# Message layers of a graph network: spread tiles in pairs over three double PSUM banks, and small products in two blocks a step

## The chip, the cores and the metric

The program runs on the eight cores of one Trainium2 chip. Each core does its share of the 128 graphs with the same instructions. The metric is the device time of the slowest core, in microseconds (us). The profile is that of the slowest core of one execution (core 7).

## What is computed

Four layers of a graph network run one behind the other over 128 graphs with 64 nodes and 128 features; behind each stands x = layernorm(x + layer(x)). The change touches layer 0 and the second half of layer 2, whose inner parts have the same form:

```python
# layer 0, twice:
m = relu(ai[:, :, None, :] + aj[:, None, :, :] + b1[l])     # every pair (i, j)
m = einsum('bijd,od->bijo', m, w2[l]) + b2[l]
h = h + (m * adj_mask[..., None]).sum(axis=2)
# layer 1: scores = relu(pre) @ A2_w; softmax over neighbours; relu(h_self + agg)
# layer 2: y = layernorm(relu(hi + hj + b1) @ W2 + b2); out = einsum('bij,bijh->bih', adj, y)
# layer 3: A_norm @ X @ W.T + b, relu
```

## The kernel before

A core works on 8 units, each a pair of graphs. A **step** s is one unit in one message layer: s = 0 to 7 and 8 to 15 are the two rounds of layer 0 (NEAR_L0 = 16), s = 16 to 23 are the second part of layer 2 (NEAR = 24). A step has eight **tiles**, k = 0 to 3 and b = 0, 1, each of 128 x 1024 values of pairs.

A tile passes through three engines. PE's **spread** (L343) copies rows of A from `spread` into a double PSUM bank by a product with a bf16 selection matrix, in two instructions. DVE's **form** (L487) takes the maximum of the tile and -C and writes it into `pairs`. PE's **weigh** (L357), once for the two tiles of one k, sums the pairs of each node into `sums_b` with weights of the adjacency. PSUM has the double banks wide[0], wide[1] and `side`, and the single banks `misc` and `sums_b`. A tile goes to wide[b], so spread n waits until form n-2 is done (`maxed`). In step 16 the tiles k < 3 all go through `side`, since layer 2's first part still uses the wide banks.

Around the tiles of a step PE has small products, all into `misc`: **project** (L316, L280) makes A and C of step s+2; **gather** (L372, L374) adds what C and the sums of step s-1 give, transposed, into R; **output** (L379) multiplies R of step s-2 with the second weight; **turn** (L303, only steps that make 8 to 15) transposes the unit's x for its second round. `near_pe(pe, s, k)` writes PE's order by hand, block by block: one block has a spread, a weigh two blocks behind, a spread, and then perhaps a small product: output in block 0, turn in block 1, project in 2, gather in 3.

ACT copies what PE leaves in `misc` and `sums_b`: the copy of R transposed, `near_copy_rt` (L452), of the output (L457), of the sums r (L445, four instructions), of the turned x (L415), of A and of C with either sign (L420, L424, L425), and `near_window` (L437), the weights for the weigh. All of it is in one hand-written order; an ACT instruction that waits holds all that stand behind it. POOL has the unit's remaining sums: base (L565, L569), join (L550), select (L522, L525) and split of A into three bf16 parts (L510 to L516), which SP then sends by DMA into `spread`. DVE has the forms and, from step 10 on, statistics for the normalization (L495, L632, L643).

At the end of layer 0, layer 1 (attention) begins: in steps 12 to 15 PE and ACT make its five linear maps through `side` (L672 on PE, `l1_lin_act` on ACT, q by L700), `l1_widen_q` (L710) copies q into wide[0], and DVE's attention forms (L740) start from there; POOL takes some of them (L751), ACT the relu of those (L756), PE the scores (L768). In layer 2's second part, step 18 holds the column sums of the adjacency weights on PE (`l2_sum_pe`, L1003), and step 22 the staging of layer 3: `l3_stage_act` (L1014, four activations on ACT), then `l3_gather` on PE (L1031) behind the gather of step 21.

Of the kernel before, what the change touches and what calls it, by code (L numbers as in the profile page):

```python
# [18 lines left out]
ALU = mybir.AluOpType  # L19
# [64 lines left out]
def pairs_slot(s, k):  # L84

    return (k + len(FORM_ORDER)) % 4 if s >= NEAR_L0 else k

# [40 lines left out]
def program(nc, out, x_nodes, x_feats, adj_cross, adj_diag, adj_nodes_d, adj_rows_d,  # L128
# [12 lines left out]
    with ctx:  # L141
# [57 lines left out]
        pool_tile = sb("pool_tile", [P, 2, TILE])  # L199
        squares = pool_tile[:, :, :].rearrange("p z (h c) -> p z h c", h=2)  # L200
# [46 lines left out]
                            "maxed weighted r_out selected rt_filled rt_out o_filled o_out fin x_new")  # L247
# [51 lines left out]
        def near_turn(pe, s):  # L299

            pe.wait_ge(near["x_new"], s - NU + 1)
            after(pe, near["o_out"], outs_copied(s - 3))
            nc.tensor.transpose(near_t, x[:, s % NU, :], ident[:, :]).then_inc(near["t_filled"], 1)  # L303

        def near_project(pe, s):
# [8 lines left out]
            after(pe, near["o_out"], outs_copied(s - 3))  # L314
# [4 lines left out]
        def near_in_side(s, k):  # L319

            return s == NEAR_L0 and k < 3

        def near_bank(s, k, b):
            return side if near_in_side(s, k) else wide[b]

        def near_spread(pe, s, k, b):

            n = 8 * s + 2 * k + b
            if k == 0 and b == 0:
# [9 lines left out]
            if (s, k) == (NEAR_L0, 3):  # L339
                pe.wait_ge(l2["squared"], 2 * NG * TILES - 1 + b)  # L340
            for h in range(2):
                of_half = slice(2 * RG * h, 2 * RG * h + 2 * RG)
                m = nc.tensor.matmul(near_bank(s, k, b)[:, h * CH:(h + 1) * CH], sel[of_half, b, :],  # L343
                                     spread[of_half, s % 2, k * CH:(k + 1) * CH], start=True, stop=True)
            m.then_inc(near["spreaded"], 1)

        def near_weigh(pe, s, k):

            pe.wait_ge(near["maxed"], 8 * s + 2 * k + 2)
# [11 lines left out]
        def near_gather(pe, s):  # L361
# [8 lines left out]
            blocks = near_blocks(s)  # L370
            for b in range(2):
                nc.tensor.matmul(near_p[:, b * N:(b + 1) * N], c_pos[:, s % 4, b, :], blocks[:, b * N:(b + 1) * N],  # L372
                                 start=(b == 0), stop=False)
            nc.tensor.matmul(near_p[:, 0:P], r_own[:, s % 2, :], ident[:, :], start=False, stop=True) \  # L374
                .then_inc(near["rt_filled"], 1)
# [6 lines left out]
        def near_pe(pe, s, k):  # L382
            first, last = (NEAR_L0, NEAR) if l2b(s) else (0, NEAR_L0)
            early = s == NEAR_L0
            if early and k == 3:
                near_spread(pe, s + 1, 0, 0)
            elif not early and (s, k) != (NEAR_L0 + 1, 0):
                near_spread(pe, s, k, 0)
            elif early and k == 2:
                near_spread(pe, s, 3, 0)  # L390
                l2_mean(pe, NG * TILES - 1)
                near_spread(pe, s, 3, 1)
# [4 lines left out]
            if not early:  # L397
                near_spread(pe, s, k, 1)
            if k == 0 and s - 2 >= first:
                near_output(pe, s - 2)  # L400
            if k == 1 and NU <= s + 2 < NEAR_L0:
                near_turn(pe, s + 2)
            if k == 2 and s + 2 < last:
                near_project(pe, s + 2)
            if k == 3 and s > first:
                if s == 1:
                    pe.wait_ge(loaded["ident"], 16)
                    pe.wait_ge(loaded["w1"], 16)
                near_gather(pe, s - 1)
# [7 lines left out]
        def near_copy_ac(act, s):  # L417
# [3 lines left out]
            after(act, near["maxed"], 8 * (s - 3))  # L421
# [38 lines left out]
        def near_act_out(act, s):  # L460
            if s - 2 >= (NEAR_L0 if l2b(s) else 0):
                near_copy_rt(act, s - 2)
                near_copy_o(act, s - 2)

# [3 lines left out]

        def near_act_in(act, s):
            last = NEAR if l2b(s) else NEAR_L0  # L470
            if NU <= s + 2 < NEAR_L0:
                near_copy_xt(act, s + 2)
# [4 lines left out]

# [1141 lines left out]
```

## Time and profile before

| | |
|---|---|
| median of three runs | 493.87 us (493.65 to 498.44) |
| profiled execution | 497.65 us |
| its span on the slowest core (7) | 495.9 us |
| spans of cores 0 to 7 | 491.6, 489.0, 492.5, 492.3, 492.4, 495.7, 490.3, 495.9 |
| mean granted TensorE clock, cores 0 to 7 | .985 .987 .981 .985 .977 .976 .985 .976 |
| busy: PE, DVE, ACT, POOL | 443.8 (89%), 408.2 (82%), 227.3 (46%), 195.4 (39%) |
| forms of the message layers (L487, DVE) | 186 instructions, 217.9 us |
| PE spread L343, weigh L357 | 73.5 us, 102.9 us |
| shares of the chain that ended last | PE 70%, DVE 10%, ACT 8%, POOL 5% |

The span is the time from the first to the last instruction of a core; the execution's own time holds some 1.8 us more. In the profile's rows a start and a busy time are given, then engine, line, operation, output and inputs by name. The message steps of layer 0 lie between about 28 and 173 us, attention to about 250, layer 2's first part to about 403, its second part to 478, layer 3 from there to the end.

### The profile page before, as it was taken

To read this page: it belongs to the slowest core of one execution; us is meant where nothing else is said; L and a number is where in the kernel's file an instruction comes from. 1 tells how busy PE (TensorE), PEld (TensorE's weight loads), DVE (VectorE), ACT (ScalarE), POOL (GpSimd) and SP (SyncE) were. 2 spreads that over 40 slices of the span, in tenths; PEclk is the share of its full clock that TensorE was granted. 3 is DMA by queue.
4 is the path that set the end of the run, shared out by engine and by line. 5 is a ranking of instruction groups with operands and counts; after the bars stand their busy time and mean duration, and the time that the engine had idled before them with its cause. 6 is when DMAs were issued, how large, how long until landed. Compare 5 with 4: busy or idle time off the path is not lost.

```text
span 495.9 us, 7233 instructions; the slowest of 8 cores (489.0 to 495.9 us)
## 1 busy us (share of the span) xinstructions
PE 443.8 (89%) x2666; PEld 159.9 (32%) x2666; DVE 408.2 (82%) x415; ACT 227.3 (46%) x422; POOL 195.4 (39%) x301
## 2 busy tenths in 40 slices
PE   2788999999998979789899989999999998999882
PEld 1222333333333223133233333333343323333332
DVE  5799999999999899769889473778555279999986
ACT  2024222332323438757576676766757532322323
POOL 2344786455455288949002000001004115556541
PEclk9999999999999999879899999999999999999995
DMA  3630000000000000000000000000000000000001
GB/s 98 194 122 10 9 11 16 9 9 14 12 11 9 0 1 1 1 0 2 0 1 1 1 0 0 0 1 0 1 1 8 9 0 14 11 10 11 9 0 42
DMA packets 12490, 8.06 MB, mean 16 GB/s; under 512 B 10272, under 2 KB 11296, under 8 KB 12456
## 3 DMA queue, kind: packets, MB, share of 16 engines
q1 hardware_dynamic: 11672, 6.20, 4.7%
q0 software_dynamic: 352, 1.08, 0.7%
q8 instruction: 21, 0.34, 0.3%
q10 hardware_dynamic: 432, 0.33, 0.3%
q14 instruction: 13, 0.11, 0.1%
HBM read 4.72 MB, written 0.52 MB: 11 GB/s over the span
## 4 chain that ended last, share of the span: by engine, by line
PE 70%; DVE 10%; ACT 8%; POOL 5%; issue 4%; DMA 2%; ACTq 0%; POOLq 0%; DVEq 0%
PE wide L954 20%; PE sums_b L357 17%; PE wide L343 8%; DVE pairs L487 6%; POOL pool_tile L751 4%; PE side L973 3%; PE sums_b L973 3%; ACT r_sb L445 3%; PE misc L280 2%; PE misc L372 2%; PE misc L379 2%; PE misc L316 2%; PE sums_b L768 2%; ACT pool_tile L961 2%; DVE pairs L919 1%
## 5 line engine op out<-in xcount | busy, mean ns | idle before, releaser
L487 DVE TENSOR_TENSOR pairs<-wide,c_neg 128x1024 f32<-128x1024 f32 x186 | 217.9, 1216 | 10.9 <-PE wide L343 7.1
L954 PE MATMUL wide<-pairs,w 128*128 128x512 f32 x256 | 123.4, 616 | 2.3 <-ACT pool_tile L961 2.3
L919 DVE TENSOR_TENSOR pairs<-p,q 128x2048 f32<-128x2048 f32 (+1 forms) x33 | 76.2, 2323 | 38.1 <-PE wide L954 27.1
L357 PE MATMUL sums_b<-pairs,windows 128*32 128x512 f32 x768 | 102.9, 608 | 4.9 <-ACT r_sb L445 3.9
L961 ACT ACTIVATE pool_tile<-wide,cols 128x1024 f32<-128x1024 f32 x64 | 70.9, 1114 | 40.8 <-PE wide L954 40.3
L343 PE MATMUL wide<-spread,sel 64*128 64x512 bf16 x372 | 73.5, 393 | 16.8 <-DVE pairs L487 10.9
L954 PEld LDWEIGHTS wide<-pairs,w 128*128 128x128 f32 x256 | 45.4, 191 | 71.6 <-issue 67.6
L343 PEld LDWEIGHTS wide<-spread,sel 64*128 64x128 bf16 x372 | 17.8, 93 | 113.7 <-DVE pairs L487 79.5
L510 POOL TENSOR_TENSOR a_full<-a_sb,rows 128x128 f32<-128x128 f32 x23 | 14.4, 626 | 87.6 <-ACT a_sb L420 87.5
L751 POOL TENSOR_TENSOR pool_tile<-p,q 128x2048 f32<-128x2048 f32 x11 | 39.7, 3622 | 9.1 <-PE sums_b L768 6.9
L740 DVE TENSOR_TENSOR pairs<-p,wide 128x2048 f32<-128x2048 f32 x19 | 42.3, 2276 | 0.0
L445 ACT ACTIVATE r_sb<-sums_b,block_of 128x128 f32<-128x128 f32 x92 | 26.3, 369 | 27.9 <-PE sums_b L357 27.9
L420 ACT COPY a_sb<-misc 128x128 f32<-128x128 f32 x24 | 6.4, 265 | 64.9 <-PE misc L280 52.9
L996 POOL TENSOR_TENSOR weights<-inv_rows,adj_rows 128x512 f32<-128x512 f32 x2 | 2.6, 1296 | 82.8 <-DVE inv_rows L990 82.8
L937 ACT ACTIVATE pairs<-pairs 128x2048 f32<-128x2048 f32 x16 | 30.4, 1903 | 2.5 <-DVE pairs L919 2.5
L522 POOL TENSOR_TENSOR r_half<-r_sb 128x256 f32<-128x256 f32 x23 | 16.9, 733 | 33.5 <-ACT r_sb L445 33.4
L357 PEld LDWEIGHTS sums_b<-pairs,windows 128*32 128x32 f32 x768 | 15.8, 108 | 28.5 <-issue 25.3
L756 ACT ACTIVATE pool_tile<-pool_tile 128x2048 f32<-128x2048 f32 x11 | 21.0, 1908 | 5.4 <-POOL pool_tile L751 5.3
L457 ACT COPY o_sb<-misc 128x128 f32<-128x128 f32 x22 | 5.9, 266 | 36.8 <-PE misc L379 36.8
L550 POOL TENSOR_TENSOR x<-f_sums,o_sb 128x128 f32<-128x128 f32 x22 | 10.0, 457 | 30.1 <-ACT o_sb L457 29.0
L452 ACT COPY rt_sb<-misc 128x128 f32<-128x128 f32 x24 | 6.3, 264 | 32.3 <-PE misc L374 32.2
L565 POOL TENSOR_SCALAR f_sums<-rows,node 128x128 f32<-128x128 f32 x32 | 19.1, 603 | 0.3
(197 smaller groups left out, 517.0 us busy)
## 6 DMA issues: line engine op xcount, KB each, us to landing
spread<-parts SPq DMA_DIRECT2D x142, 16.0 KB
w<-in_mats SPq DMA_DIRECT2D x1, 768.0 KB, 10.9
rows<-in_row_pack SPq DMA_DIRECT2D x1, 640.0 KB, 8.9
adj_rows<-in_adj_rows_d POOLq DMA_DIRECT2D x1, 512.0 KB, 5.4
adj_loops<-in_adj_diag POOLq DMA_DIRECT2D x1, 512.0 KB, 6.4
x<-in_x_nodes SPq DMA_DIRECT2D x1, 512.0 KB, 9.7
x_t<-in_x_feats SPq DMA_DIRECT2D x1, 384.0 KB, 7.6
adj_blocks<-in_adj_cross SPq DMA_DIRECT2D x1, 320.0 KB, 7.5
```

The source lines that it names most:

```text
L343: m = nc.tensor.matmul(near_bank(s, k, b)[:, h * CH:(h + 1) * CH], sel[of_half, b, :], spread[of_half, s % 2, k * CH:(k + 1) * CH], start= ...
L357: m = nc.tensor.matmul(near_sums[32 * q:32 * q + 32, :], windows[:, s % 4, q, 32 * k:32 * k + 32], pairs[:, pairs_slot(s, k), at * CH:(at ...
L445: m = nc.scalar.activation(r_sb[:, e, :], near_sums[:, e * D:(e + 1) * D], ACT.Copy, scale=block_of[:, e:e + 1])
L487: nc.vector.tensor_tensor(pairs[:, pairs_slot(s, k), b * 2 * CH:(b + 1) * 2 * CH].rearrange("p (h i d) -> p h i d", h=2, d=D), near_bank(s ...
L740: nc.vector.tensor_tensor(tile_out(forms[:, form_slot("l1", g, n), :]), a, c, ALU.max).then_inc(l1["formed"], 1)
L751: nc.gpsimd.tensor_tensor(tile_out(pool_tile[:, m % 2, :]), a, c, ALU.subtract).then_inc(l1["pooled"], 1)
L756: nc.scalar.activation(pool_tile[:, m % 2, :], pool_tile[:, m % 2, :], ACT.Relu).then_inc(l1["relued"], 1)
L919: nc.vector.tensor_tensor(out_of[:, rows_of], a[:, rows_of], c[:, rows_of], ALU.add) \
L937: nc.scalar.activation(slot, slot, ACT.Relu).then_inc(l2["relued"], 1)
L954: m = nc.tensor.matmul(wide[h][:, c * CH:(c + 1) * CH], w[:, W2C, :], forms[:, form_slot("l2", tile), (2 * h + c) * CH:(2 * h + c + 1) * C ...
L961: nc.scalar.activation(squares[:, tile % 2, h, :], wide[h][:, :], ACT.Square, bias=cols[:, C_B2C:C_B2C + 1]) \
L973: m = nc.tensor.matmul(scores[g][32 * q:32 * q + 32, :], window_mean[:, 31 - t:63 - t], squares[:, tile % 2, q // 2, (q % 2) * CH:(q % 2 + ...
```

## The change

- Steps 3 to 13 and 19 to 21 (`near_ring`) use three double banks, wide[0], wide[1] and `side`, each tile the one that was used longest ago. A spread then waits for the form three tiles back. The other steps keep two banks.
- In these steps PE's block is two spreads and then the weigh. Elsewhere it stays spread, weigh, spread.
- In all steps PE's small products stand in two blocks: project and output behind block 1, turn (for s+3 in place of s+2) and gather behind block 3. The gather's product with the identity comes first.
- ACT's order in a step becomes: copy r, copy o, copies of A and C, window, then copy rt of the step s-1 (before: of s-2, at the start of the step) and the copy of the turned x. What stands at a step's end for attention or layer 3 comes behind or between these.
- POOL's join stands behind the select.
- A path for forms on POOL and ACT is added (`near_by_pool` and what calls it); its condition holds for no step.
- The first spreads into `side`, and the first users of `side` afterwards, wait for each other.

```diff
+def near_ring(s):
+    return 3 <= s < NEAR_L0 - 2 or NEAR_L0 + 3 <= s < NEAR - 2
+def near_by_pool(s, k, b):
+    return (k, b) == (3, 1) and s < 0
...
+def near_banks():
+    last, banks = [-2, -1, -3], []
+    for n, (s, k, _) in enumerate(SPREADS):
+        usable = (2,) if near_in_side(s, k) else (0, 1, 2) if near_ring(s) else (0, 1)
+        bank = min(usable, key=lambda one: last[one])
+        banks.append((bank, last[bank]))
+        last[bank] = n
+    return banks
...
+            if before >= 0:
+                near_taken(pe, before)
             if near_in_side(s, k):
-                pe.wait_ge(near["maxed"], n)
                 pe.wait_ge(l2["lin_out"], 3 * NG)
                 pe.wait_ge(l2["std_out"], 1)
-            else:
-                after(pe, near["maxed"], n - 1)
...
+            elif bank == 2 and before < 0:
+                pe.wait_ge(b2c_out, 1)
+            elif bank == 2 and before < 8 * (NEAR_L0 + 1) <= n:
+                pe.wait_ge(l2["sum_out"], NG)
...
         def near_pe(pe, s, k):
...
+            if near_ring(s):
+                near_spread(pe, s, two)
             if k >= 2:
                 near_weigh(pe, s, k - 2)
             elif s > first:
                 near_weigh(pe, s - 1, k + 2)
-            if not early:
-                near_spread(pe, s, k, 1)
-            if k == 0 and s - 2 >= first:
+            if not early and not near_ring(s):
+                near_spread(pe, s, two)
+            if k == 1 and s + 2 < last:
+                near_project(pe, s + 2)
+            if k == 1 and s - 2 >= first:
                 near_output(pe, s - 2)
-            if k == 1 and NU <= s + 2 < NEAR_L0:
-                near_turn(pe, s + 2)
-            if k == 2 and s + 2 < last:
-                near_project(pe, s + 2)
             if k == 3 and s > first:
...
+                if NU <= s + 3 < NEAR_L0:
+                    near_turn(pe, s + 3)
                 near_gather(pe, s - 1)
...
+        def near_act_turn(act, s):
+            near_rectify(act, s)
+            if s - 1 >= (NEAR_L0 if l2b(s) else 0):
+                near_copy_rt(act, s - 1)
+            if NU <= s + 3 < NEAR_L0:
+                near_copy_xt(act, s + 3)
...
+                if s == NU + GU + 3:
+                    l1_lin_act(act, 0, 3)
+                near_act_turn(act, s)
+                if s == NU + GU + 2:
                     l1_lin_act(act, 0, 1)
                 if s == NU + GU + 3:
-                    l1_lin_act(act, 0, 3)
                     l1_lin_act(act, 0, 4)
             l1_widen_q(act)
-            near_copy_rt(act, NEAR_L0 - 2)
...
+                near_act_turn(act, s)
                 if s == NEAR_L0 + GU + 2:
                     l3_stage_act(act, 0)
-            near_copy_rt(act, NEAR - 2)
```

PE, a step of the first round (step 5): `wide` and `side` are the double banks, L343 and L408 the spread, L357 and L455 the weigh, L316 with L280 and L373 with L336 the project, L379 and L478 the output. Before:

```order
L343 MATMUL wide1<-spread,sel 128x512 x2
L379 MATMUL misc<-w,rt_sb 128x128
L343 MATMUL wide0<-spread,sel 128x512 x2
L357 MATMUL sums_b<-pairs,windows 32x512 x4
L343 MATMUL wide1<-spread,sel 128x512 x2
L343 MATMUL wide0<-spread,sel 128x512 x2
L357 MATMUL sums_b<-pairs,windows 32x512 x4
L343 MATMUL wide1<-spread,sel 128x512 x2
L316 MATMUL misc<-w,x0_t 128x128
L280 MATMUL misc<-w,x0_t 64x128 x4
```

and now:

```order
L408 MATMUL wide0<-spread,sel 128x512 x2
L408 MATMUL wide1<-spread,sel 128x512 x2
L455 MATMUL sums_b<-pairs,windows 32x512 x4
L408 MATMUL side<-spread,sel 128x512 x2
L408 MATMUL wide0<-spread,sel 128x512 x2
L455 MATMUL sums_b<-pairs,windows 32x512 x4
L373 MATMUL misc<-w,x0_t 128x128
L336 MATMUL misc<-w,x0_t 64x128 x4
L478 MATMUL misc<-w,rt_sb 128x128
```

The spreads stand in pairs and take the banks in turn; the output has moved from the block ahead to stand behind the project.

ACT, from step 15 into attention: `hn`, `p1`, `q1` are linear maps of attention, the copy of q1 into `wide0` is `l1_widen_q`. Before:

```order
L703 ACTIVATE hn<-side,cols 128x512
L445 ACTIVATE r_sb<-sums_b,block_of 128x128 x4
L703 ACTIVATE p1<-side,cols 128x512
L700 ACTIVATE q1<-side 128x512
L710 COPY wide0<-q1 128x512
L452 COPY rt_sb<-misc 128x128
```

and now:

```order
L816 ACTIVATE hn<-side,cols 128x512
L548 ACTIVATE r_sb<-sums_b,block_of 128x128 x4
L560 COPY o_sb<-misc 128x128
L816 ACTIVATE p1<-side,cols 128x512
L555 COPY rt_sb<-misc 128x128
L813 ACTIVATE q1<-side 128x512
L823 COPY wide0<-q1 128x512
```

The copy of R transposed of step 14 stood behind q and its wide copy, and stands ahead of both now.

ACT, from step 22 into step 23: `xs1` is what `l3_stage_act` writes. Before:

```order
L452 COPY rt_sb<-misc 128x128
L457 COPY o_sb<-misc 128x128
L445 ACTIVATE r_sb<-sums_b,block_of 128x128 x4
L1014 ACTIVATE xs1<-x,node 128x128 x4
L452 COPY rt_sb<-misc 128x128
```

and now:

```order
L548 ACTIVATE r_sb<-sums_b,block_of 128x128 x4
L560 COPY o_sb<-misc 128x128
L555 COPY rt_sb<-misc 128x128
L1128 ACTIVATE xs1<-x,node 128x128 x4
L1153 COPY s_t<-side 128x512
```

The copy of R transposed of step 21 stood behind the four staging activations, and stands ahead of them now.

## Rows read from the trace of the kernel before

**Rows 1.** Busy us (x instructions) of PE, PEld, DVE, ACT, POOL in stretches, PE clock, DMA, GB/s

```profile
45.15:151.32 106.17, 101.17 (x738) 36.13 (x740) 103.90 (x98) 30.46 (x116) 62.75 (x117) 1.00 0.05 12
173.10:244.00 70.90, 60.22 (x482) 21.41 (x478) 63.15 (x53) 43.52 (x51) 50.54 (x22) 0.90 0.00 1
```

**Rows 2.** Waits over the span: engine, line, released by: us, times, longest

```profile
PEld wide L343 <- DVE pairs L487: 79.5, 99, 1.8
```

**Rows 3.** Timeline of DVE: start, us, operation, count, idle before and releaser

```profile
29.87 9.13 DVE L487 TENSOR_TENSOR pairs<-wide,c_neg 128x1024 f32<-128x1024 f32 x8
...
151.03 0.37 DVE L632 BATCH_NORM_AGGREGATE mean_var<-halves 128x2 f32<-128x6 f32 x4
```

**Rows 4.** Timeline of PE in steps 9 and 10

```profile
104.14 0.49 PE L379 MATMUL misc<-w,rt_sb 128*128 128x128 f32 x2
104.56 0.39 PE L343 MATMUL wide<-spread,sel 64*128 64x512 bf16 x2
104.88 1.06 PE L357 MATMUL sums_b<-pairs,windows 128*32 128x512 f32 x8
105.88 0.39 PE L343 MATMUL wide<-spread,sel 64*128 64x512 bf16 x2
...
108.61 0.49 PE L316 MATMUL misc<-w,xt_near 128*128 128x128 f32 x2
...
109.62 0.39 PE L343 MATMUL wide<-spread,sel 64*128 64x512 bf16 x2
...
111.26 0.66 PE L372 MATMUL misc<-adj_blocks,c_pos 128*128 128x64 f32 x4
...
112.13 0.39 PE L343 MATMUL wide<-spread,sel 64*128 64x512 bf16 x2
```

**Rows 5.** Timeline of PE at the start of step 16, two spreads in a row

```profile
401.95 0.39 PE L343 MATMUL side<-spread,sel 64*128 64x512 bf16 x2
402.18 0.38 PE L343 MATMUL wide<-spread,sel 64*128 64x512 bf16 x2
```

**Rows 6.** Timeline of ACT, the copy out of `side` in step 2

```profile
44.82 0.16 ACT L1338 COPY cols<-side 128x1 f32<-128x1 f32 x1 [1.29 <-PE side L1463]
```

**Rows 7.** Timeline of all engines from layer 0 into attention

```profile
170.29 0.60 ACT L700 ACTIVATE q<-side 128x512 f32<-128x512 f32 x1 [2.00 <-PE side L672]
...
172.80 0.27 ACT L452 COPY rt_sb<-misc 128x128 f32<-128x128 f32 x1 [0.27 <-PE misc L374]
173.08 2.28 DVE L740 TENSOR_TENSOR pairs<-p,wide 128x2048 f32<-128x2048 f32 x1
...
194.75 3.62 POOL L751 TENSOR_TENSOR pool_tile<-p,q 128x2048 f32<-128x2048 f32 x1 [1.73 <-PE side L768]
```

**Rows 8.** Timeline of PE in step 18

```profile
422.67 1.05 PE L1003 MATMUL side<-ones,w_blocks 128*128 128x1 f32 x8
423.66 0.39 PE L343 MATMUL wide<-spread,sel 64*128 64x512 bf16 x2
```

**Rows 9.** Timeline of all engines, steps 22 and 23

```profile
463.72 2.34 DVE L487 TENSOR_TENSOR pairs<-wide,c_neg 128x1024 f32<-128x1024 f32 x2
463.83 1.65 ACT L1014 ACTIVATE xs<-x,node 128x128 f32<-128x128 f32 x4 [1.48 <-DVE node L651]
...
464.98 0.39 PE L343 MATMUL wide<-spread,sel 64*128 64x512 bf16 x2 [1.10 <-DVE pairs L487]
...
465.98 0.28 DVE L495 BATCH_NORM_STATS2 halves<-x 128x6 f32<-128x128 f32 x1
466.18 2.33 DVE L487 TENSOR_TENSOR pairs<-wide,c_neg 128x1024 f32<-128x1024 f32 x2
...
467.59 0.27 ACT L452 COPY rt_sb<-misc 128x128 f32<-128x128 f32 x1 [2.12 <-PE misc L374]
...
468.38 0.39 PE L343 MATMUL wide<-spread,sel 64*128 64x512 bf16 x2
...
468.81 1.22 DVE L487 TENSOR_TENSOR pairs<-wide,c_neg 128x1024 f32<-128x1024 f32 x1 [0.30 <-PE wide L343]
```

More of the change, by code:

```diff
@@ L86, in pairs_slot, with near_order, near_in_side, last_in_bank @@
     return (k + len(FORM_ORDER)) % 4 if s >= NEAR_L0 else k
+def near_ring(s):
+    return 3 <= s < NEAR_L0 - 2 or NEAR_L0 + 3 <= s < NEAR - 2
+def near_by_pool(s, k, b):
+    return (k, b) == (3, 1) and s < 0
+def near_order(s):
+    natural = [(s, k, b) for k in range(4) for b in range(2)]
+    return natural[:1] + natural[7:] + natural[1:7] if near_by_pool(s, 3, 1) else natural
+SPREADS = [tile for s in range(NEAR) for tile in near_order(s)]
+NEAR_DVE = [tile for tile in SPREADS if not near_by_pool(*tile)]
+NEAR_POOL = [tile for tile in SPREADS if near_by_pool(*tile)]
+def near_in_side(s, k):
+    return s == NEAR_L0 and k < 3
+def near_banks():
[6 more added lines that the diff above has]
+    return banks
+NEAR_BANKS = near_banks()
+def last_in_bank(bank, until):
+    return max(n for n, (at, _) in enumerate(NEAR_BANKS[:8 * until]) if at == bank)
+def maxed_through(s, k=3):
+    return sum(tile[:2] <= (s, k) for tile in NEAR_DVE)
+def pooled_through(s, k=3):
+    return sum(tile[:2] <= (s, k) for tile in NEAR_POOL)
 def place(g, pos):
@@ L317, in near_project, with near_bank, near_taken, near_spread @@
             for_both_parities(near_p[:, P:3 * P], near_xt(s), wj).then_inc(near["ac_filled"], 1)
[L319 to L329, printed above, removed]
+        def near_bank(n):
+            return (wide[0], wide[1], side)[NEAR_BANKS[n][0]]
+        def near_taken(eng, n):
+            tile = SPREADS[n]
+            if tile in NEAR_POOL:
+                eng.wait_ge(near["copied"], NEAR_POOL.index(tile) + 1)
+            else:
+                eng.wait_ge(near["maxed"], NEAR_DVE.index(tile) + 1)
+        def near_spread(pe, s, n):
+            bank, before = NEAR_BANKS[n]
+            _, k, b = SPREADS[n]
+            if n % 8 == 0:
                 pe.wait_ge(flat[s % 2], flat_count(s))
@@ new lines, in near_add, with near_rectify @@
+        def near_add(g_eng, s):
+            if not near_by_pool(s, 3, 1):
+                return
+            m = NEAR_POOL.index((s, 3, 1))
+            g_eng.wait_ge(near["copied"], m + 1)
+            g_eng.wait_ge(near["c_out"], s + 1)
+            at = near_wide_a[:, m % 4, :].rearrange("p (h i d) -> p h i d", h=2, d=D)
+            nc.gpsimd.tensor_tensor(at, at, c_pos[:, s % 4].unsqueeze(2).to_broadcast([P, 2, 4, D]), ALU.add) \
+                .then_inc(near["added"], 1)
+        def near_rectify(act, s):
+            if not near_by_pool(s, 3, 1):
+                return
+            m = NEAR_POOL.index((s, 3, 1))
+            act.wait_ge(near["added"], m + 1)
+            act.wait_ge(near["weighted"], 4 * s)
+            nc.scalar.activation(pairs[:, pairs_slot(s, 3), 2 * CH:4 * CH], near_wide_a[:, m % 4, :], ACT.Relu) \
+                .then_inc(near["rectified"], 1)
@@ L1328, in _ @@
                 near_act_sums(act, s)
+                near_act_out(act, s)
                 near_act_in(act, s)
```

87 lines of the change are left out of this document (55 added, 32 removed).

## The prediction

> **What bounds the kernel now.** I read the busy table by stage first, because the change lies in the message steps alone. From the first form of step 3 to the first form of step 14 (45.15 to 151.32, eleven steps) DVE is busy 103.90 of 106.17 us, PE 101.17 at the full 2.4 GHz clock [rows 1]. Both look full, so the sum of waits decides: PE's weight loads for the spread wait 79.5 us in all for DVE's forms, 99 times, the longest 1.8 us [rows 2]. That is the lock-step of two double banks: the spread of tile n waits until form n-2 has left the bank, and form n waits for that spread. The price of the lock-step is the distance of two forms. Where the spread is there in time, eight forms last 9.13, so the pitch is (9.13-1.21)/7 = 1.131 us [rows 3]. In the eleven steps the mean pitch is 106.17/88 = 1.206. Where PE sets the pitch it is a spread and a weigh between two spreads: 105.88-104.56 = 1.32 [rows 4]. So a step takes 9.65 (106.17/11), and one that only DVE limits would take 8 x 1.131 = 9.05.
>
> From PE's rows I take the distance from the start of a group to the start of the next [rows 4]: spread to other work S 0.32, weigh W 1.00, output O 0.42, project P 1.01, gather G 0.87; the turn T, one pass where the output is two, at no more than O, 0.42. Two spreads one behind the other are 0.23 apart [rows 5]. From a spread's start to its form's start is 468.81-468.38 = 0.43, and from a form's end to the spread that waited for it 464.98-(463.72+1.21) = 0.05 [rows 9].
>
> **The change, part by part.**
>
> *Three banks in steps 3 to 13 and 19 to 21.* PE's work for a ring step is 4(0.23+0.32) + 4 x 1.00 + 1.01 + 0.42 + 0.87 + 0.42 = 8.92, against 9.28 with eight single spreads; both differ from DVE's 9.05, the first by -0.13, the second by +0.23. So only the ring makes DVE the bound. The fullest block is k=1, spread, spread, weigh, project, output. With three banks the spread of tile n starts at the earliest at the end of form n-3 (its start + 1.21, and 0.05). Then S, W, P, O = 2.75 pass before the next spread, and 0.43 before its form: 1.26 + 2.75 + 0.43 = 4.44, against four forms of 1.131 = 4.52. It holds by 0.08. Block k=3 with T and G in place of P and O (2.61) holds by 0.22. PE's own total shows that it comes back to this lead in each step. So I take 1.131 for all 88 forms: 99.53. On top, DVE's statistics from step 10 on are no longer hidden in waits: 0.20 in each of four steps (465.98 to 466.18 [rows 9]) = 0.80; the aggregates and reciprocal ahead of 151.32 about 0.4 (0.29 for the aggregates, from 151.03 to the form at 151.32 [rows 1, 3]). The first spread into the third bank waits for ACT's copy out of it at 44.82 + 0.16 [rows 6]: form at 44.98 + 0.05 + 0.43 = 45.46 in place of 45.15, so 0.31. Together 99.53 + 0.80 + 0.4 + 0.31 = 101.04: **5.1 us gained**. Bounds: 0 (PE still sets a pitch of 1.206) and 6.6 (no extras).
>
> *ACT's order at step 15.* The copy of R transposed for step 14 now stands ahead of q's copy. In the trace q is copied at 170.29, and the copy that is put ahead of it waits for the gather until 172.80 and takes 0.27; DVE's first attention form follows its last message form at 173.08 [rows 7]. In the new order q starts at 173.07, takes 0.60, its widened copy (same shape) as long again: 174.26, so the first attention form is 1.2 late. What is late next: DVE's attention forms in a row, PE's scores behind them, then POOL's form at 194.75, which already waits 1.73 for a score [rows 7]. **1.2 us lost**; 0 if the stage has slack further on, 1.7 if PE's scores lose their place too.
>
> *Step 18, two banks.* Block k=1 now holds project, output and the column sums of layer 2 (0.99 to the next spread, 422.67 to 423.66 [rows 8]). From spread (18,1,1) to (18,2,0) there pass 0.32 + 1.01 + 0.42 + 0.99 = 2.74 in place of 1.32: 1.42 late. The blocks behind it hold less, so their four forms run at 1.131 in place of 1.32 and give back 0.75. **0.6 lost** (0 to 1.4).
>
> *Ring in steps 19 to 21.* 3 x (9.65 - 9.05 - 0.20 for statistics) = **1.2 gained** (0 to 1.8).
>
> *ACT's order at step 22.* The same copy, for step 21, now stands ahead of the four staging activations of layer 3 (1.65 us, at 463.83), and the copy waits for a gather until 467.59 [rows 9]. The staging now ends at 467.59 + 0.27 + 1.65 = 469.51. PE's layer-3 gather, which needs it, stands right behind the gather of step 21 on PE, ahead of the first spread of step 23. That spread comes at 469.51 + 0.2 = 469.7 in place of 468.38: **1.3 lost**, with DVE and then the end of the kernel behind it (0 if layer 3's tail has slack; 1.6 at most).
>
> *At nothing:* the turn one step earlier (its input is a tile finished five steps before), POOL's join behind the select (POOL is busy 62.75 of 106.17 [rows 1]), steps 0 to 2, 14, 16 and 17 (two banks, same work in another block; the project that moves ahead of a spread in step 16 meets a DVE that is waiting for layer 2). The pool forms that the diff brings in are never used, since their condition is s < 0. If that cover failed, each would cost at most one project, 1.0. Step 23 loses about 0.05.
>
> Sum: 5.1 - 1.2 - 0.6 + 1.2 - 1.3 - 0.05 = 3.15. The profiled execution took 497.65 with a span of 495.86 on the slowest core; the sum makes it 494.5 and 492.7. The median of the runs is 493.87, so I forecast 493.87 - 3.15 = **490.7**.
>
> **Rivals.**
>
> *Losses at the hand-overs are hidden.* Core 7, the slowest, may not be limited there by the chain that I priced. Then 5.1 - 0.6 + 1.2 - 0.05 = 5.65 remain: 488.2; with only the attention's 1.2 hidden, 489.5. Against it: POOL already waits for PE in that stretch [rows 7].
>
> *Block k=1 overshoots its reserve.* It rests on 0.08 us. If a switch of operand type or a late release costs more, one form a step is at the old pitch: 14 x (1.32 - 1.131) = 2.6 fewer: 493.3.
>
> *The clock.* By the table of times core 1 ends at 489.0, core 7 at 495.9; the attention stage on core 7 has PE at 0.90 [rows 1], which is a fifth of its 70.9 us at 1.2 GHz in place of 2.4. If the new timing spares core 7 one fall, it gains about half of the 6.9 us between the two: 487.3. Other side, **slower than before**: PE now stands about 1.3 us at step 22 and again at the start of the attention; if the clock falls to 1.2 GHz behind such a stand and stays there, PE-bound work takes twice as long, and half the length of the fall is lost. From 6.3 us of it on, the whole gain of 3.15 is gone; a fall of 10 us more gives 490.7 + 5 = 495.7. For it: the clock did fall in the attention stage. Against it: in the eleven steps, in which PE stands for DVE in every step, the granted clock stays at 1.00 [rows 1, 2]. The Trainium skill, "TensorE: Matmul & The Clock Gate", section "A second HAM failure mode: psum-queue depth-cycling", tells of a kernel in which PE, cycling through PSUM banks, idled so often between groups that the clock went up and down; by that the three banks would be in danger; the two banks, cycled in the same way here, do not agree with it.
>
> *The form's pitch is longer than 1.131.* With 1.192 a step is 9.54 and the eleven steps take 104.9 + 1.5 = 106.4: the ring gains nothing, steps 19 to 21 lose 0.3, and the rest makes 493.87 + 3.7 = 497.6. The unbroken rows of 1.131 speak against it [rows 3]. That figure is what the Trainium skill, "VectorE: DVE Perf Modes", section "The TRN2 errata — SBUF-src ops pay a fixed extra latency per instruction", makes of such an operation, 120 cycles and one per element at 0.96 GHz: (120+1024)/0.96 = 1192 ns, an estimate; the row here is of the same form, and decides.
>
> **How the numbers follow.** Forecast 0.55 (its own range 489.5 to 491.9, from the bounds of the two hand-overs); hidden losses 0.15; k=1 overshoots 0.10; clock better 0.07; clock worse 0.10; longer pitch 0.03. The range from 487.0 to 495.0 leaves out the worst of the clock cases and the longer pitch, and a little at the low end. A measurement here tells about 1% from no change, that is 488.9 to 498.8. Faster: the clock case, most of the hidden losses and a tail of the forecast, 0.25. Slower: the worst of the falling clock, 0.05. Within: 0.70.
>
> **What would show it.** Right: the first form of step 14 comes about 5 us earlier, counted from step 3, with most pitches at 1.13; the waits of PE's spread for DVE are still there, those of DVE for the spread gone. A pitch of 1.3 once a step, always at (s,2,0), is the overshoot. At the hand-over, a gap of about 1.2 us ahead of the first attention form, with ACT's q copy right behind its copy of R; at step 22, PE idle ahead of the layer-3 gather, and its releaser ACT's staging. In step 18 a gap ahead of form (18,2,0). Wrong: the eleven steps still at over 105 us; or more or longer stretches at half clock than before on the slowest cores.

## The result

| | before | changed |
|---|---|---|
| median of the runs taken side by side | 497.48 us (22) | 493.91 us (22) |
| ratio, with 95% interval | | 0.9939 (0.9918 to 0.9960) |
| span of the slowest core in the profile | 495.9 | 496.9 |
| median span of a core, of the slowest core | 491.1, 495.6 | 489.0, 492.5 |
| median span of a core with a mean clock of 0.987 or more | 489.6 | 487.0 |

The change makes the kernel 0.6% faster. The last two lines, from the cores' spans in the runs of both kernels beside the experiments (e7 below), show why the metric is noisy: a core whose clock hardly falls ends some 5 to 6 us ahead of the slowest of eight. The profiled execution of the changed kernel took 498.73 and is one of its slow ones, so its span of 496.9 says nothing about the change.

The page of the changed kernel is that of core 1, whose clock fell more often than any other's in that execution:

```profile
span 496.9 us, 7236 instructions; the slowest of 8 cores (486.4 to 496.9 us)
PE 444.0 (89%) x2666; PEld 160.4 (32%) x2666; DVE 405.2 (82%) x415; ACT 225.7 (45%) x422; POOL 194.0 (39%) x301
PE 53%; DVE 28%; issue 8%; ACT 5%; POOL 4%; DMA 2%; ACTq 0%; DVEq 0%; POOLq 0%
```

Part of the chain that ended last has moved from PE to DVE: DVE holds 28% of it, where it held 10%, and PE 53%, where it held 70% (52% and 29% on the page of e7, the same kernel). All further rows are of core 6, whose clock stayed at 2.4 GHz until 474 us. Its eleven ring steps, steps 3 to 13, in the columns of [rows 1]:

```profile
core 6: us, PE busy (x) PEld busy (x) DVE busy (x) ACT busy (x) POOL busy (x), PEclk, DMA share, GB/s
45.01:145.70 100.69, 96.04 (x744) 34.36 (x742) 100.69 (x97) 29.74 (x117) 63.05 (x119) 1.00 0.06 13
```

DVE is busy in all of the 100.69 us, where it was busy 103.90 of 106.17. Over the whole span the weight loads of the spread still wait for DVE, at the wide banks for 54.2 and at `side` for 9.9 (79.5 in [rows 2]); in the ring steps, where DVE never stands, that is PE's spare time:

```profile
PEld wide L408 <- DVE pairs L597: 54.2, 74, 2.3
```

The timeline of DVE around step 5 shows the pitch, the time from the start of one form to the start of the next: three forms in 3.39, one after the other through the three banks (`wide` twice, then `side`), 1.131 each [rows 3]:

```profile
62.06 1.21 DVE L597 TENSOR_TENSOR pairs<-side,c_neg 128x1024 f32<-128x1024 f32 x1
63.19 2.34 DVE L597 TENSOR_TENSOR pairs<-wide,c_neg 128x1024 f32<-128x1024 f32 x2
65.45 1.21 DVE L597 TENSOR_TENSOR pairs<-side,c_neg 128x1024 f32<-128x1024 f32 x1
66.58 2.34 DVE L597 TENSOR_TENSOR pairs<-wide,c_neg 128x1024 f32<-128x1024 f32 x2
```

and PE's timeline of the fullest block of that step, k=1 ([rows 4] has the same work in four blocks):

```profile
64.46 0.39 PE L408 MATMUL wide<-spread,sel 64*128 64x512 bf16 x2 [0.47 <-DVE pairs L597]
64.78 1.06 PE L455 MATMUL sums_b<-pairs,windows 128*32 128x512 f32 x8
65.78 0.49 PE L373 MATMUL misc<-w,x_t 128*128 128x128 f32 x2
66.19 0.66 PE L336 MATMUL misc<-w,x_t 128*64 128x128 f32 x8
66.78 0.49 PE L478 MATMUL misc<-w,rt_sb 128*128 128x128 f32 x2
67.20 0.39 PE L408 MATMUL wide<-spread,sel 64*128 64x512 bf16 x2
```

The last spread starts at 67.20, so its form could start at 67.63; the form ahead of it started at 66.58, so DVE takes it at 66.58 + 1.131 = 67.71. The reserve is 0.08, as worked out. At the hand-over to attention, all engines [rows 7]:

```profile
167.19 0.27 ACT L555 COPY rt_sb<-misc 128x128 f32<-128x128 f32 x1 [4.46 <-PE misc L472]
167.35 0.60 ACT L813 ACTIVATE q<-side 128x512 f32<-128x512 f32 x1
167.99 0.59 ACT L823 COPY wide<-q 128x512 f32<-128x512 f32 x1
168.61 4.48 DVE L853 TENSOR_TENSOR pairs<-p,wide 128x2048 f32<-128x2048 f32 x2 [1.00 <-ACT wide L823]
```

DVE stands 1.00 ahead of its first attention form, and its releaser is q's wide copy behind the copy of R transposed. (The linear maps of attention stand in steps 14 and 15, not from 12 on as the section on the kernel says.) Step 22 [rows 9]:

```profile
456.76 0.27 ACT L555 COPY rt_sb<-misc 128x128 f32<-128x128 f32 x1 [5.09 <-PE misc L472]
456.92 1.65 ACT L1128 ACTIVATE xs<-x,node 128x128 f32<-128x128 f32 x4
457.56 1.55 PE L1146 MATMUL side<-adj_loops,xs 128*128 128x128 f32 x8 [0.84 <-ACT xs L1128]
459.04 0.39 PE L408 MATMUL wide<-spread,sel 64*128 64x512 bf16 x2
459.47 1.23 DVE L597 TENSOR_TENSOR pairs<-wide,c_neg 128x1024 f32<-128x1024 f32 x1 [1.74 <-PE wide L408]
```

The staging stands behind the copy, PE's layer-3 gather behind the staging, the spread behind that, and DVE waits 1.74.

**The ledger.** The distances between the first forms of steps, from DVE's timeline, differ by less than 0.1 us among the cores of a kernel wherever the clock does not fall, so stages of different executions can be subtracted. Here in us, at full clock; e1 to e8 are the experiments below.

| stage | before | changed | e1 | e2 | e3 | e4 | e6 | e8 |
|---|---|---|---|---|---|---|---|---|
| step 2: across DVE's preparation | 2.84 | 3.39 | 2.84 | 3.39 | 3.39 | 3.02 | 3.01 | 3.02 |
| step 2: its rest, up to step 3 | 4.53 | 4.86 | 4.92 | 4.53 | 4.86 | 4.87 | 4.53 | 4.53 |
| steps 3 to 13 | 106.13 | 100.69 | 102.66 | 105.41 | 100.68 | 100.68 | 100.67 | 100.66 |
| step 15 to 16 (attention, layer 2) | 221.75 | 222.88 | 221.80 | - | 221.77 | 222.90 | 222.6 | 221.77 |
| steps 16, 17 | 30.20 | 29.53 | 30.20 | 29.53 | 29.53 | 29.53 | 29.56 | 29.52 |
| step 18 | 9.83 | 10.48 | 9.83 | 10.48 | 10.48 | 9.86 | 9.86 | 9.86 |
| steps 19 to 21 | 29.12 | 28.01 | 28.16 | 29.33 | 28.01 | 28.02 | 28.01 | 28.01 |
| step 22 | 10.44 | 11.80 | 10.46 | 11.80 | 10.36 | 11.80 | 10.36 | 10.36 |
| step 23 | 8.57 | 8.45 | 8.57 | 8.45 | 8.45 | 8.45 | 8.45 | 8.45 |

(For e2 no core went through attention at full clock. Step 0 varies between 10.3 and 11.8 from core to core in every kernel and is left out; step 14 is 11.0 to 11.1, step 1 9.64 and the part behind the last form 18.5 in all.) From before to changed this is +0.55 +0.33 -5.44 +0.06 (step 14) +1.13 -0.67 +0.65 -1.11 +1.36 -0.12 = -3.26.

### The profile page after: what moved, and what is told of

Read it like the earlier page. It is cut to its first block, busy times and chain, and to the rows that moved or that the text cites. A ratio compares the mean times of both kernels' runs of the same rounds, so it can differ in the third digit from the quotient of the medians.

```text
span 496.9 us, 7236 instructions; the slowest of 8 cores (486.4 to 496.9 us)
## 1 busy us (share of the span) xinstructions
PE 444.0 (89%) x2666; PEld 160.4 (32%) x2666; DVE 405.2 (82%) x415; ACT 225.7 (45%) x422; POOL 194.0 (39%) x301
## 4 chain that ended last, share of the span: by engine, by line
PE 53%; DVE 28%; issue 8%; ACT 5%; POOL 4%; DMA 2%; ACTq 0%; DVEq 0%; POOLq 0%
DVE pairs L597 21%; PE wide L1068 20%; PE sums_b L455 7%; PE wide L408 4%; PE sums_b L1087 3%; PE side L1087 3%; POOL pool_tile L865 3%; PE side L882 2%; PE sums_b L882 2%; ACT pool_tile L1075 2%; PE misc L336 2%; DVE pairs L1033 1%; DVE pairs L853 1%; DMA rows<-in_row_pack 1%; PE side L785 1%
## 5 line engine op out<-in xcount | busy, mean ns | idle before, releaser
L597 DVE TENSOR_TENSOR pairs<-wide,c_neg 128x1024 f32<-128x1024 f32 x148 | 173.8, 1215 | 10.7 <-PE wide L408 9.6
L455 PE MATMUL sums_b<-pairs,windows 128*32 128x512 f32 x768 | 104.8, 619 | 0.9 <-DVE pairs L597 0.7
L408 PE MATMUL wide<-spread,sel 64*128 64x512 bf16 x296 | 57.3, 399 | 19.0 <-DVE pairs L597 15.0
L597 DVE TENSOR_TENSOR pairs<-side,c_neg 128x1024 f32<-128x1024 f32 x44 | 53.5, 1216 | 14.3 <-PE side L408 14.3
L865 POOL TENSOR_TENSOR pool_tile<-p,q 128x2048 f32<-128x2048 f32 x11 | 39.7, 3621 | 11.8 <-PE sums_b L882 6.7
L408 PEld LDWEIGHTS wide<-spread,sel 64*128 64x128 bf16 x296 | 13.8, 93 | 85.2 <-DVE pairs L597 56.5
L455 PEld LDWEIGHTS sums_b<-pairs,windows 128*32 128x32 f32 x768 | 15.4, 109 | 28.8 <-issue 25.1
L408 PE MATMUL side<-spread,sel 64*128 64x512 bf16 x88 | 17.3, 389 | 2.2 <-DVE pairs L597 1.9
L1087 PE MATMUL side<-pool_tile,window_mean 128*32 128x512 f32 x128 | 17.0, 605 | 2.1 <-ACT pool_tile L1075 2.0
```

The costliest lines, as they stand in the source:

```text
L408: m = nc.tensor.matmul(near_bank(n)[:, h * CH:(h + 1) * CH], sel[of_half, b, :], spread[of_half, s % 2, k * CH:(k + 1) * CH], start=True, ...
L455: m = nc.tensor.matmul(near_sums[32 * q:32 * q + 32, :], windows[:, s % 4, q, 32 * k:32 * k + 32], pairs[:, pairs_slot(s, k), at * CH:(at ...
L597: nc.vector.tensor_tensor(pairs[:, pairs_slot(s, k), b * 2 * CH:(b + 1) * 2 * CH].rearrange("p (h i d) -> p h i d", h=2, d=D), near_bank(n ...
L865: nc.gpsimd.tensor_tensor(tile_out(pool_tile[:, m % 2, :]), a, c, ALU.subtract).then_inc(l1["pooled"], 1)
L1087: m = nc.tensor.matmul(scores[g][32 * q:32 * q + 32, :], window_mean[:, 31 - t:63 - t], squares[:, tile % 2, q // 2, (q % 2) * CH:(q % 2 + ...
```

## The experiments

After the result the theory (A) was that the parts add up: the ring gains all, the new order of products and copies loses all. Its rival (B) was that the ring needs the grouping of the products.

**Ring alone (e1).** The kernel before with the banks and the pairs of spreads, nothing else:

```diff
             if near_ring(s):
                 near_spread(pe, s, two)
...
             if k == 0 and s - 2 >= first:
                 near_output(pe, s - 2)
...
             if k == 2 and s + 2 < last:
                 near_project(pe, s + 2)
```

> The kernel before with the three banks and the pairs of spreads in the same 14 steps, and nothing else: PE's small products stay in four blocks, ACT's and POOL's order stay. Theory A (the parts add up: ring -5.4 in steps 3 to 13 and -1.1 in steps 19 to 21, first spread into the third bank +0.3; all that was lost comes from the new order of the small products and copies): 6.2 us under the kernel before, ratio about 0.9875, with every form pitch in the ring steps at 1.13, the first attention form right behind the last message form, and step 22 to 23 as before (10.4). Rival B (PE keeps ahead of DVE only because the small products stand in two blocks): pitches of 1.2 to 1.3 come back in each ring step, gain 2 us or less, ratio 0.995 or above.

Measured: 494.26, ratio 0.9939 (0.9920 to 0.9958). The hand-overs are as before, as A has it, but the eleven steps take 102.66, not 100.7: rival B holds in part. The timeline of PE, ACT and DVE in step 5 shows what A had overlooked (the weigh is L420 here, the spread L406, the project L371 and L335, the form L553):

```profile
66.43 1.06 PE L420 MATMUL sums_b<-pairs,windows 128*32 128x512 f32 x8
67.43 0.39 PE L406 MATMUL wide<-spread,sel 64*128 64x512 bf16 x2
67.56 1.15 ACT L511 ACTIVATE r_sb<-sums_b,block_of 128x128 f32<-128x128 f32 x4 [1.30 <-PE sums_b L420]
67.92 0.39 PE L406 MATMUL side<-spread,sel 64*128 64x512 bf16 x2
68.85 1.06 PE L420 MATMUL sums_b<-pairs,windows 128*32 128x512 f32 x8 [0.55 <-ACT r_sb L511]
69.85 0.49 PE L371 MATMUL misc<-w,x_t 128*128 128x128 f32 x2
70.04 1.22 DVE L553 TENSOR_TENSOR pairs<-side,c_neg 128x1024 f32<-128x1024 f32 x1
70.86 0.60 PE L406 MATMUL wide<-spread,sel 64*128 64x512 bf16 x4
71.29 2.36 DVE L553 TENSOR_TENSOR pairs<-wide,c_neg 128x1024 f32<-128x1024 f32 x2
```

The first weigh of a step writes into the sums bank that ACT is still emptying after the last weigh of the step before, 1.15 us of copies. ACT stood ready for them (it had waited 1.30 for PE), so ACT's order in the kernel before is not what makes the wait. From the second spread of this block, k=2, to the next spread there now pass 70.86 - 67.92 = 2.94. By the prediction's own working for a block that is 1.26 + 2.94 + 0.43 = 4.63 against 4.52, 0.11 too long, and the form behind it starts 71.29 - 70.04 = 1.25 after the one ahead in place of 1.13. The lead of PE is gone there, so the gather in block 3 makes the first form of the next step late as well (1.26). In the changed kernel project and output, 1.43, stand between the two weighs. The waits of the weigh for ACT, from the view of that line, before and then with the ring alone; the changed kernel has no such row:

```profile
  ACT r_sb L445: 3.9, 16
```

```profile
  ACT r_sb L511: 8.1, 16
```

**Order alone (e2).** The changed kernel with `near_ring` false everywhere:

```diff
-    return 3 <= s < NEAR_L0 - 2 or NEAR_L0 + 3 <= s < NEAR - 2
+    return s < 0
```

> The changed kernel with the ring off: two banks everywhere, the small products in two blocks and the new orders of ACT and POOL kept. Theory A: in the 14 steps block 1 has 0.32+1.01+0.42 = 1.75 between two spreads and block 3 0.32+0.42+0.87 = 1.61 where the turn stands, which the two banks can't hide; a step takes some 10.1 without turn and up to 10.5 with it, against 9.63 before, so 11 steps lose 7 to 9 us, three steps 1.5, and the hand-overs 3.7 as in the changed kernel: 10 to 14 us over the kernel before, ratio 1.02 to 1.03. Rival (the grouping of products costs nothing by itself): only the 3.7 of the hand-overs, ratio 1.007.

Measured: 502.12, ratio 1.0091 (1.0057 to 1.0124). The working was wrong, and the rival near: the eleven steps take 105.41, 0.7 less than before, while the losses at the hand-overs stay where a stage could be read. The weigh's waits for ACT are gone here too; whether they alone make the 0.7 is not shown. By its stages e2 is some 2.4 above the kernel before (with the changed kernel's 1.13 for attention); the other 1.9 of its 4.3 is not accounted for. So in these steps the ring alone gives 3.47, the new order of products and copies alone 0.72, both 5.44: more than the sum, 4.19.

**ACT's two old orders (e3).**

```diff
                 if s == NU + GU + 3:
                     l1_lin_act(act, 0, 3)
+                    l1_lin_act(act, 0, 4)
+                    l1_widen_q(act)
                 near_act_turn(act, s)
...
+                if s == NEAR_L0 + GU + 2:
+                    l3_stage_act(act, 0)
                 near_act_turn(act, s)
-                if s == NEAR_L0 + GU + 2:
-                    l3_stage_act(act, 0)
```

> The changed kernel with ACT's two old orders at the hand-overs: at step 15 q's copy and its wide copy ahead of the copy of R transposed, at step 22 the four staging activations ahead of it. Theory A: first attention form 1.1 us earlier against the last message form, step 22 to 23 10.4 in place of 11.8; 2.5 us under the changed kernel, 5.5 under the kernel before, ratio about 0.989. Rival (the stretches behind have slack): the two gaps close, but the span falls by under 1 us against the changed kernel, ratio about 0.994. Theory C on the clock (the falls to half at about 174 us on five of eight cores come from PE's stand at the start of attention): no core falls near 174 here. If the falls stay, they have another cause.

Measured: 493.47, ratio 0.9926 (0.9900 to 0.9952). Both stages are back (221.77 and 10.36): 2.55 us that no stage behind gives back, on cores at full clock. The time of the slowest core shows little of it: the interval holds the rival's 0.994, and theory A's 0.989 lies just below it. On the clock, see below.

**Three places (e4).** Step 0's project, POOL's split of step 4, the column sums of step 18:

```diff
-            if k == 1 and s + 2 < last:
+            if k == (1 if s else 2) and s + 2 < last:
                 near_project(pe, s + 2)
...
+            if s == 4:
+                eng.wait_ge(prep, 7)
...
-                    if (s, k) == (NEAR_L0 + 2, 1):
+                    if (s, k) == (NEAR_L0 + 2, 2):
                         l2_sum_pe(pe, 1, proj)
```

> The changed kernel with three edits in places that can be read apart: in step 0 alone the project goes back to block 2; POOL's split of step 4 waits until DVE's preparation of layer 2's weights (L1201 to L1211) is done; in step 18 the column sums stand in block 2 in place of block 1. Theory A: step 0 takes 0.7 less (the project stood, at 1.2 GHz, in front of a spread that DVE waited for); DVE's preparation takes 1.7 in place of 2.26 us, since POOL no longer works beside it, with the split still in time for step 4; step 18 takes 9.8 in place of 10.5. Together 1.9 under the changed kernel, ratio to before about 0.990. Rival for the preparation (its operations last as long without POOL beside them): 2.2 us again, and step 4 late by the delayed split.

Measured: 492.79, ratio 0.9899 (0.9865 to 0.9934). Step 0 is no shorter (10.5 to 11.7): that guess falls, what varies there varies in every kernel. Step 18 is back at 9.86. The preparation of layer 2's weights gets shorter where POOL no longer works. First the changed kernel, then this one (lines shifted by two), DVE and POOL:

```profile
39.01 0.46 POOL L620 TENSOR_TENSOR a_full<-a_sb,rows 128x128 f32<-128x128 f32 x1
39.06 0.49 DVE L1207 TENSOR_SCALAR rows<-rows,w_mean 128x128 f32<-128x128 f32 x1
39.42 0.46 POOL L621 TENSOR_TENSOR parts<-a_sb,rows 128x128 bf16<-128x128 f32 x1
39.58 0.45 DVE L1210 TENSOR_TENSOR w<-w,rows 128x128 f32<-128x128 f32 x1
```

```profile
38.41 0.46 POOL L662 TENSOR_TENSOR x<-f_sums,o_sb 128x128 f32<-128x128 f32 x1
38.51 0.44 DVE L1208 TENSOR_SCALAR w<-w,w_mean 128x128 f32<-128x128 f32 x1
38.87 0.27 DVE L1209 TENSOR_SCALAR rows<-rows,w_mean 128x128 f32<-128x128 f32 x1
39.18 0.29 DVE L1212 TENSOR_TENSOR w<-w,rows 128x128 f32<-128x128 f32 x1
```

The two operations beside which POOL has gone fall from 0.49 and 0.45 to 0.27 and 0.29, and the one that POOL's join still overlaps stays at 0.44. So the preparation gives back 0.37 of the 0.55, where 0.56 was expected from e4; the join takes most of the rest. The forms, which read PSUM, last 1.21 with POOL beside them or not. The Trainium skill, "GPSIMD Engine Reference", section "1. Specifications", says that POOL shares its ways into SBUF with the vector engine, and that they collide in DVE operations with two SBUF inputs or in a two-port mode; these rows agree for such an operation (`w<-w,rows`). The two with one tensor and a scalar slow down as well, and whether those run in a two-port mode no row shows.

**Products in a later block (e5).** The changed kernel, with project and output one block later in the ring steps:

```diff
-            if k == 1 and s + 2 < last:
+            if k == (2 if near_ring(s) else 1) and s + 2 < last:
                 near_project(pe, s + 2)
```

> The changed kernel with project and output in block 2 in place of block 1 in the ring steps; the rest as it is. Theory D (the two products in block 1 are worth what they cover: between the last weigh of a step, in block 1, and the first of the next, in block 2, ACT must empty the sums bank, 1.15 us): the first weigh waits some 0.55 for ACT as in the run with the ring alone, and block 2 then holds 0.32+0.55+1.00+1.43 = 3.30 between two spreads, 1.26+3.30+0.43 = 4.99 against 4.52, so that a form pitch in the step is 0.3 to 0.5 longer: steps of 9.3 to 9.5, steps 3 to 13 take 103.5 to 105.5 in place of 100.7. Rival (what matters is only that the products stand together): 9.05 a step, 100.7.

Measured (one execution): 501.62; the eleven steps take 105.05. The size is as theory D said, 9.32 a step from step 5 to 9; the way there is another. PE waits 0.52 for a bank in block 1, since it has nothing else to do there, then only some 0.15 ahead of the weigh, which the profile puts down to no engine. Block 2 then holds too much: 2.94 from its second spread (67.77 on core 1) to the next (70.71), as in e1, where the changed kernel's fullest block holds 2.74. From step 10 on DVE's statistics wait for the later output as well, and a step takes 9.9. So the place of the products matters for two reasons at once: what they cover, and how evenly PE's work lies over the blocks.

**Everything mended (e6), and the order of the banks (e8, with e9 as e6 again).** e6 is e3 and e4 (without its step 0), with the first ring tile in a wide bank, so that nobody waits for the third one. e7 is the changed kernel beside it. e8 sets one tile of step 13 into another bank:

```diff
-        usable = (2,) if near_in_side(s, k) else (0, 1, 2) if near_ring(s) else (0, 1)
+        usable = (2,) if near_in_side(s, k) else (0, 1, 2) if near_ring(s) and n != 24 else (0, 1)
...
-        usable = (2,) if near_in_side(s, k) else (0, 1, 2) if near_ring(s) and n != 24 else (0, 1)
+        usable = (2,) if near_in_side(s, k) else (0, 2) if n == 110 else (0, 1, 2) if near_ring(s) and n != 24 else (0, 1)
```

> The changed kernel with all that the experiments so far showed: ACT's two old orders at the hand-overs, the column sums of step 18 in block 2, POOL's split of step 4 behind DVE's preparation, and the first ring tile in a wide bank, so that the third bank's copy is not waited for. By stages against the changed kernel: step 2 0.37 + 0.33 less, into attention 1.1 less, step 18 0.6 less, step 22 1.4 less: 3.8, so 7.0 under the kernel before on a core without clock falls (about 483 against 490), ratio about 0.986. Rival (the time is that of the slowest of eight cores, and that core is set by how its clock falls in attention): the undisturbed cores show the 3.8, the time shows 1 to 3 of it, ratio 0.988 to 0.992.

> The changed kernel as it is, beside the others on one chip, for its stages and its clock falls. The ledger: 100.7 for steps 3 to 13, 11.8 for step 22, 10.5 for step 18; a core without falls 487 against 490 before; ratio to before 0.994. If the clock falls near 43 and 174 us come from PE's stands at DVE's preparation in step 2 and at the start of attention, some of the eight cores show them here and none does in the run with everything mended, whose stands are shorter; if they come by chance, both show them alike.

> The kernel with everything mended, and one tile (the next to last of step 13) put into wide[0] instead of wide[1], so that the two banks of steps 14 and 15 stand in the order of the changed kernel again. Theory (the order of the banks decides for which form q's wide copy waits: with the first ring tile in a wide bank the very last form of layer 0 sat in wide[0], the copy waited for it, and the first attention form came 0.7 us after it): from step 15 to 16 without clock falls 221.8 in place of 222.6, step 2 to 3 as short as with everything mended (4.53), a core without falls 482.4, 7.7 under the kernel before, ratio about 0.985. Rival (the 0.8 comes from elsewhere in attention): 222.6 again.

> The kernel with everything mended, unchanged, beside the one with the bank order restored on the same chip: 222.6 from step 15 to 16 without clock falls, 0.8 us slower than that one on cores without falls; by time of the slowest core the two can't be told apart by more than 1 us.

Measured: e6 491.26, ratio 0.9876 (0.9839 to 0.9914), e9 490.86, ratio 0.9861 (0.9837 to 0.9886); e7 494.40, ratio 0.9940 (0.9911 to 0.9969); e8 **487.46, ratio 0.9834 (0.9787 to 0.9882)**, the fastest. e6 had every stage as expected but one: 222.6 into attention. With n = 24 in a wide bank the two banks of steps 14 and 15 had changed places; the last form of all sat in wide[0], into which q is copied. ACT and DVE in e6, then in e8:

```profile
166.12 0.59 ACT L825 COPY wide<-q 128x512 f32<-128x512 f32 x1 [2.36 <-DVE pairs L597]
166.74 2.29 DVE L855 TENSOR_TENSOR pairs<-p,wide 128x2048 f32<-128x2048 f32 x1 [0.71 <-ACT wide L825]
```

```profile
165.93 0.59 ACT L825 COPY wide<-q 128x512 f32<-128x512 f32 x1 [1.04 <-DVE pairs L597]
166.74 0.27 ACT L555 COPY rt_sb<-misc 128x128 f32<-128x128 f32 x1 [0.22 <-PE misc L472]
167.07 4.47 DVE L855 TENSOR_TENSOR pairs<-p,wide 128x2048 f32<-128x2048 f32 x2
```

In e8 DVE goes from its last form into attention without a gap, and the stage is 221.77 again. By the stages of the table (and step 14, +0.06) e8 is 7.2 us under the kernel before. Its time is 10.1 lower than that beside it (497.56). The rest probably lies in how the clocks of the slowest cores fell, which six runs do not settle. Nor do they settle how far e8 is ahead of e9, whose stages differ by 0.8: the medians are 3.4 apart, where no more than 1 was expected, but the two intervals overlap. For e6 the interval holds the theory's 0.986 and most of the rival's 0.988 to 0.992 alike.

**The clock.** The granted clock of each core shows where it fell from 2.4 to 1.2 GHz. Two places differ between kernels. At about 43 us, behind DVE's preparation, PE waits 2.02 for the forms in the changed kernel:

```profile
42.43 0.39 PE L408 MATMUL wide<-spread,sel 64*128 64x512 bf16 x2 [2.02 <-DVE pairs L597]
```

With the long preparation (changed, e2, e3, e5, e7) 8 of 40 cores fell there, and the stretch up to step 3 then took 6.0 to 6.8 in place of 4.5 to 4.9; with a shorter one (before, e1, e4, e6, e8, e9) none of 48. And between 173 and 183 us, at the start of attention: where q's copy stands behind the copy of R transposed (changed, e2, e4, e5, e7) 16 of 40 cores fell, where it stands ahead (before, e1, e3, e6, e8, e9) none of 48. In core 0 of the changed kernel and then in e3, the clock is the third number from the right:

```profile
160.00:200.00 40.00, 35.87 (x336) 12.93 (x332) 36.24 (x31) 21.01 (x34) 29.99 (x20) 0.96 0.01 1
```

```profile
160.00:200.00 40.00, 35.12 (x340) 12.17 (x332) 37.63 (x33) 21.76 (x36) 31.05 (x21) 1.00 0.01 1
```

PE stands there 1.39 and then 1.13, where in e3 it stands 0.29 and 1.13. What the fall costs is read from the distance between the last message form and the thirteenth attention form on DVE: 34.39 in the cores of the changed kernel without it (5 and 6), 34.91 where the clock was low for 3.4 us (0, 2, 4 and 7), 36.05 where for 6.9 (1 and 3). So it costs 0.5 or 1.7. The fall at 43 us costs 1.5 to 1.9 in step 2, and where it runs on into step 3 (three cores) another 1.0 to 2.4 there. In e4, with the same stand at the start of attention, no core fell; why one core falls and another does not is not shown. The long falls later in attention (about 205 to 240 us), which cost some 5 us, are in the kernel before as well, come to some cores in eight of the eleven profiled executions, and the slowest core has them in all eight.

## Why the prediction was right or wrong

- **The sum** was -3.15 and the ledger gives -3.26; the ratio of the sum, 0.9936, lies beside the measured 0.9939. The time came at 493.91, 3.2 above the 490.7: inside the range of 487.0 to 495.0, but by the width of the range, since from the base as it was measured the forecast would be a gain of 6.8, and 3.6 came. The step that failed for the time is the base: "The median of the runs is 493.87, so I forecast 493.87 - 3.15". That was a median of three runs of a metric that takes the slowest of eight cores; with 22 runs it is 497.48. The profiled execution's own 497.65, from which the same step had made 494.5, was the better base. The range that the prediction gives its own forecast, 489.5 to 491.9, does not follow from its bounds of the two hand-overs: those make it 488.2 to 491.5.
- **What can be told from no change** was taken as "about 1%", and 0.70 was put on less than that. The change does lie within 1%, but the interval (0.9918 to 0.9960) tells it clearly from none.
- **Three banks in steps 3 to 13**: 5.13 forecast with the wait for the third bank, measured 5.44 - 0.33 = 5.11. Pitch, statistics, the wait and the reserve of 0.08 are as worked out. But "So only the ring makes DVE the bound" failed, and with it the working that sets a whole step of PE's work (8.92 or 9.28) against DVE's 9.05. Turn and gather take 0.88 in step 5 of the changed kernel, not 1.29, and with the turn at its 0.17 even eight single spreads come to 9.03; yet the kernel before takes 9.63 a step, with the turn in it (steps 6 to 9) and without (4 and 5). What decides is whether PE keeps its lead in each block, and there PE's wait for ACT's copies of the sums was left out: the ring alone leaves a step at 9.31 (e1), and the new order of the products, costed at nothing, is worth 1.97 of the 5.44. That 5.1 came out is because both edits were made together.
- **Step 15**: 1.2 forecast, 1.13 measured, not hidden anywhere; e3 takes it back. **Step 22**: 1.3 and 1.36, with the chain of copy, staging, gather and spread as told; e3 takes it back. **Step 18**: 0.6 and 0.65; e4 takes it back. The gap is where it was said, ahead of form (18,2,0), but that the size fits is luck: the form comes some 0.85 late (a pitch of 1.98 for 1.13), not 1.42, and the forms behind it give back some 0.2, not 0.75. **Steps 19 to 21**: 1.2 and 1.11.
- **"At nothing"** failed in two places that happened to cancel. Steps 0 to 2: the project comes a block earlier, with it POOL's split, and that falls on DVE's preparation: 0.55 (0.37 of it back in e4). Steps 16 and 17: the project that moved out of the end of step 16 had stood in front of the last weighs there; 0.67 gained (e1, which leaves the products in four blocks, keeps 30.20; that it is this project is read from PE's order alone). Step 23 gained 0.12 where 0.05 was to be lost.
- **Rivals.** Hidden losses: no, by e3's stages. Overshoot of block 1: no, the pitch holds. Longer pitch of 1.192: no, 1.13 in every ring step, save where a statistic stands between two forms. The falling clock behind longer stands: in part. It came at the start of attention, as that rival said, and at DVE's preparation, which it had not named, not at step 22, and cost the cores concerned 0.5 to 1.7 at the first and 1.5 to 4.3 at the second. It did not turn the result: in e7 the slowest core carries the later falls alone (492.5), in the profiled execution the new ones as well (496.9). The Trainium skill's "A second HAM failure mode: psum-queue depth-cycling" in "TensorE: Matmul & The Clock Gate" does not fit the ring: with three banks cycled the clock stays at 1.00 in all eleven steps of core 6, and on none of the 72 profiled cores with the ring does a fall begin in a ring step. The two falls that the kernels differ in begin behind PE's stands for DVE.

## What to carry to other kernels

A small product on the tensor engine is worth where it stands: put it where the engine would otherwise wait for an accumulator to be emptied, and work out each block with such waits in it before saying which engine will be the bound; the sum over a whole step does not tell. When a hand-written order is regrouped for a loop, look at each end of the loop for what now stands behind an instruction that waits, and at which buffer the last turn ends in; here these, two collisions and one wait for a bank cost 3.9 of 7.2 us, and moved lines and two tiles put into other banks give them back. Where the metric is the slowest of several cores, forecast and compare by stages at equal clock, and take the base from many runs.

## What was not expected

- Three 128x128 operations of DVE from SBUF to SBUF take 0.44 to 0.49 in place of 0.27 to 0.29 us while POOL works in SBUF; forms from PSUM are untouched.
- Ring and new order together gain 5.44 in steps 3 to 13, where alone they gain 3.47 and 0.72.
- A clock fall at the start of attention on 16 of 40 cores behind one order of ACT's copies, on none of 48 behind the other.
